# Second attention of a two-layer block: order of GpSimd's first work and of the third batch's blend

**Trace summary.** The page is one execution under the profiler, slowest core; times in us unless marked ns, Lnnn a source line. Parts: engine busy times, 40 slices in busy tenths (PEclk is TensorE's granted clock), DMA queues, the critical chain, the costliest instruction groups (busy, mean ns, idle before and its releaser), DMA issues. The chain is left out here.

```text
span 550.1 us, 13850 instructions
## 1 busy us (share of the span) xinstructions
PE 410.6 (75%) x5066; PEld 304.1 (55%) x5066; DVE 380.5 (69%) x921; ACT 260.5 (47%) x547; POOL 300.9 (55%) x557
## 2 busy tenths in 40 slices
PE   4756989999877512899999528888888877675763
PEld 4334556666545511799999404555565554453542
DVE  3246476777876688368776326588888789899972
ACT  1134566656554213566655304666676677332210
POOL 2685477666523622776763366466777224547332
PEclk9978999999997555799999756999999999898985
DMA  7695000000000420133343100000000000000000
GB/s 203 232 330 225 3 1 4 1 0 1 3 2 2 154 76 12 58 87 77 84 73 59 39 10 14 17 21 22 16 10 18 3 1 1 2 10 11 20 19 20
DMA packets 22156, 26.71 MB, mean 49 GB/s; under 512 B 3296, under 2 KB 17520, under 8 KB 21712
## 3 DMA queue, kind: packets, MB, share of 16 engines
q1 hardware_dynamic: 18512, 20.54, 11.5%
q0 software_dynamic: 2496, 5.12, 4.5%
q10 hardware_dynamic: 1088, 0.26, 0.2%
HBM read 17.73 MB, written 8.18 MB: 47 GB/s over the span
## 5 line engine op out<-in xcount | busy, mean ns | idle before, releaser
L1723 POOL DMA_INDIRECT e_rows_in<-modulated_rows,e_token_i x46 | 49.5, 1077 | 36.6 <-DVE e_token_i L1842 20.4
L1121 DVE TENSOR_REDUCE b_nmax<-b_gu 128x4 f32<-128x512 f32 x64 | 43.4, 679 | 19.4 <-PE b_gu L1382 19.4
L1284 ACT ACTIVATE b_prob<-b_prob 128x512 f32<-128x512 f32 x64 | 40.5, 633 | 31.7 <-DVE b_prob L1123 31.6
L1960 ACT ACTIVATE e_hid<-e_H,b1T 128x256 f32<-128x256 f32 x92 | 36.1, 477 | 29.5 <-PE e_H L2054 29.5
L1236 ACT COPY b_pT<-b_T 128x512 f32<-128x512 f32 x64 | 37.3, 583 | 25.5 <-PE b_T L1391 25.4
L1391 PE MATMUL b_T<-con,b_prob 128*128 128x128 f32 x256 | 41.5, 286 | 10.5 <-ACT b_pT L1236 10.5
L1391 PEld LDWEIGHTS b_T<-con,b_prob 128*128 128x128 f32 x256 | 29.7, 145 | 32.3 <-issue 16.4
L509 POOL COPY a_V<-a_vtok 32x128 f32<-32x128 f32 (+1 forms) x128 | 36.9, 288 | 18.5 <-ACT a_gz L712 13.4
L1123 DVE TENSOR_TENSOR b_prob<-b_gu,b_nmax 128x512 f32<-128x512 f32 x64 | 44.3, 692 | 2.2
L741 ACT ACTIVATE a_prob<-a_prob 128x512 f32<-128x512 f32 x48 | 30.3, 631 | 27.0 <-DVE a_prob L593 26.6
L1602 POOL DMA_INDIRECT pair_rows<-expert_rows,place x32 | 33.9, 1058 | 14.0 <-issue 7.3
(11 more groups left out here) (358 smaller groups left out, 1128.9 us busy)
## 6 DMA issues: line engine op xcount, KB each, us to landing
expert_rows<-e_y SPq DMA_DIRECT2D x23, 128.0 KB, 1.8
rows<-modulation SPq DMA_DIRECT2D x1, 2048.0 KB, 9.9
w<-in_L_ffn_W SPq DMA_DIRECT2D x1, 2048.0 KB, 15.5
expert_rows<-w SPq DMA_DIRECT2D x1, 2048.0 KB, 7.0
gates<-modulation SPq DMA_DIRECT2D x2, 512.0 KB, 4.8
e_rows<-modulation SPq DMA_DIRECT2D x1, 1024.0 KB, 4.7
out<-x SPq DMA_DIRECT2D x8, 128.0 KB, 1.8
x<-in_L_attn_x SPq DMA_DIRECT2D x1, 896.0 KB, 9.0
```

Source lines behind the costliest of these rows:

```text
L1121: link(nc.vector.tensor_reduce(mx, s3, AX, ALU.max))
L1284: nc.scalar.activation(prob[:, k % 4, :], prob[:, k % 4, :], ACT.Exp).then_inc(s_prob, 1)
L1723: nc.gpsimd.indirect_dma_start(rows_in[j % NX][:, t, :], None, m["h_dram"], bass.IndirectOffsetOnAxis(token_i[:, 2 * j + t:2 * j + t + 1], 0),
L1960: nc.scalar.activation(hid[j % 2][:, c, :], bankH[2 * (j % 2) + c // 2][:, SLOTS * (c % 2):SLOTS * (c % 2) + SLOTS], ACT.Gelu_apprx_tanh, ...
```

**Timings so far.**

| what | value |
|---|---|
| time, median of 3 runs | 554.58 us (552.97 to 556.09) |
| profiled execution | 551.9 us, its span 550.1 us |
| busy: TensorE, VectorE, GpSimd, ScalarE | 75%, 69%, 55%, 47% of the span |
| granted TensorE clock, mean | 0.884 |
| first clearing of the second attention on GpSimd | starts at 306.88 us |
| the two clearings of Kz, then the copy of fetch indices of batch 1 | 307.38 us, then 308.12 us |
| keys and queries of batch 0 copied out by ScalarE | 310.07 us, 0.59 us long |
| last of four fetches of batch 1 | starts at 313.22 us, 1.00 us on GpSimd |
| blend of batch 1 on VectorE; gate on GpSimd | 315.80 us; 317.08 us |
| stores of expert rows | 1.8 us from issue to landing |

**Task.**

```python
def second_half(x, ...):                       # x: [8, 256, 128]
    x = x + gb * _L0_ffn_ref(h, ...)           # experts: sum of two expert rows, each times its share
    h = _layernorm(x) * (1 + ca) + sa          # modulated per batch
    x = x + ga * _L1_attn_ref(h, Wq, Wk, Wv, Wo)
    ...

def _L1_attn_ref(x, Wq, Wk, Wv, Wo):           # 16 heads of 8, windows of 64 queries, 128 keys
    q, k, v = ...                              # x @ W.T, split in heads
    scores = einsum("bhnqd,bhnkd->bhnqk", qb, k2) * scale, masked
    p = softmax(scores)
    return einsum("bhnqk,bhnkd->bhnqd", p, v2) @ Wo.T
```

**Change tried.** GpSimd's list at the start of the second attention: the wait for the expert rows and the fetches of batch 1 come ahead of the four clearings (they stood behind them). The keys of batch 0 are spread right behind the clearings, ahead of the gate and normalisation of batch 1; they were spread behind both, in slot 2 of the round before batch 0. On VectorE the blend of batch 2 moves from slot 1 of batch 0 to slot 3, and its statistics from slot 3 to slot 5. All later batches keep their slots. The computation is the same.

```diff
--- before.py
+++ after.py
@@ -1044,7 +1044,7 @@
             def slot(b, k, par):
                 if k == 0 and b == LASTB:
                     modulate(0)
-                if k == 2 and has(b + 1, 0, B):
+                if k == 2 and 0 <= b < B - 1:
                     spread_keys(b + 1, 1 - par)
                 if k == 2 and has(b, 0, B - 2):
                     mix_rows(nc, pool, link, m, b + 2)
@@ -1063,13 +1063,14 @@
                 if k == 7 and has(b - 2, 0, B - 1):
                     ff_rstd(nc, pool, m, b - 2)
 
+            pool.wait_ge(m["loads"]["fill"], 16 * (4 + 3))
+            gather_rows(nc, pool, link, m, 1)
             nc.gpsimd.memset(yg[:], 0.0).then_inc(s_attended, 1)
             nc.gpsimd.memset(fyg[:], 0.0).then_inc(s_x, 1)
             for k in range(2):
                 last = nc.gpsimd.memset(Kz[k][:, :, 0:PAD], 0.0)
             link(last)
-            pool.wait_ge(m["loads"]["fill"], 16 * (4 + 3))
-            gather_rows(nc, pool, link, m, 1)
+            spread_keys(0, 0)
             mix_rows(nc, pool, link, m, 1)
             normalise(1)
             for b in range(-1, B):
@@ -1168,11 +1169,11 @@
                         step_x(i, 0)
                 if has(b, 0, B):
                     softmax_shift(NU * b + k, b, k)
-                if k == 1 and has(b, 0, B - 2):
+                if k == (1 if b else 3) and has(b, 0, B - 2):
                     combine_rows(nc, dve, link, m, b + 2)
                 if k == 3 and has(b - 2, 0, B):
                     gate_y(b - 2)
-                if k == 3 and has(b, 0, B - 2):
+                if k == (3 if b else 5) and has(b, 0, B - 2):
                     stats_of(b + 2)
                 if k == 6 and has(b - 2, 0, B - 1):
                     statistics(b - 2)
```

**After the run.** Faster: a run takes 0.73% less time than it did.

The kernel takes 550.48 us (median of 15 runs, 547.46 to 552.71) against 553.47 us before (15 runs, 550.72 to 556.09): a ratio of 0.9927, 95% interval 0.9907 to 0.9947, so 2.9 to 5.1 us less. (This ratio isn't that of the two medians, which lie 2.99 us apart, 0.9946.) The forecast was 550.4 us, from a start of 554.58 us, the median of the first three runs.

What follows compares the result with a forecast made beforehand. A serial chain, not a busy engine, was taken to bind at the second attention's start: fetch, blend, gate, statistics, normalisation, keys, scores. 7.3 - 2.6 - 0.5 gave 4.2 us gained, so 550.4 us, range 547.3 to 553.2.

Steps and rivals of the forecast that it cites:

- the first unit comes 7.3 us earlier, at the landing of the fetches: Start of second attention: clearings and keys fill batch 1's landing time; VectorE reaches the first unit about 320.0, not 327.24.
- the fetches gain nothing by standing ahead of the clearings: GpSimd, batch 1: fetches can't start before 307.9, when expert rows land; index copy already started at 308.12; next to nothing gained.
- the gate of batch 1 slips by 0.3 to 0.4 us: GpSimd, second attention's start: clearings and keys after the fetches end near 317.3, so the gate comes 0.3 to 0.4 us later.
- 0.5 us for all slipped work: Term of the sum: 0.5 us subtracted from the 7.3 us local gain for slipped work.
- batch 3's fetch lands late: Batch 3's fetches follow batch 2's normalisation (339.5 against 340.54 before) and land near 347.1; VectorE is ready at 344.5.
- its blend moves by 3.4 us: VectorE, batch 3: the blend moves only from 350.49 to 347.1, 3.4 us, though preceding units run about 6 us early.
- 2.6 of the 7.3 us go in that wait: Term of the sum: 2.6 us subtracted from the 7.3 us local gain for batch 3's late fetch.
- the slack of 1.69 us before the statistics of batch 3: VectorE idled 1.69 us between batch 3's blend and statistics; partly recovered, leaving later units 4.2 us early.
- the sum of 4.2 us: Total predicted gain: 7.3 us local gain, less 2.6 for the late fetch, less 0.5 for slipped work.
- holds VectorE little: Batch 2's fetch starts at 323.6, lands near 331.2; with its blend behind slot 3, VectorE hardly waits.
- behind batch 3 the rhythm is unchanged: Second attention after batch 3's blend and statistics: later units 4.2 us early, time per batch as before.
- strongest way to no gain: Fetch chain paces every batch; only 0.9 us from batch 3's earlier index copy remains: 553.7 us, no change (within 0.5%: 0.19).

**Why the time came out as forecast, and which terms of the forecast were off.**

Times here count from the first matrix product of the second attention (306.92 us in the trace before, 310.59 after). Unit n is slot n mod 8 of batch n div 8 and starts with VectorE's maximum; its lead is how much earlier it starts than before. The index copy is GpSimd's short copy ahead of a batch's four fetches.

**Main cause.** Spreading the keys of batch 0 while the fetches of batch 1 land starts the softmax 7.30 us earlier, and blending batch 2 two slots later keeps that lead alive; the fetches of batch 3 then take about half of it. From unit 20 to unit 59 the units ran 3.2 to 4.0 us early, most of them 3.8 to 3.9, and unit 59 3.84 us. In the traces, one of each kernel, both parts are needed: with the keys' place alone the lead at unit 59 was 0.79 us, with the slots alone 0.05 us, with both (and the clearings left ahead of the fetches) 4.18 us. The times bear this out for the keys: with both parts that kernel took 549.91 us, with the slots alone 554.54, against 553.94 before. For the slots they leave it open: the keys alone took 551.44 us, 2.5 us less than before by the medians, and the intervals of this kernel and of the one with both parts overlap (ratios 0.9927 to 0.9986 and 0.9884 to 0.9951). That the fetches of batch 3 take the rest is shown by the kernel whose blend of batch 3 waited for no fetch: its lead was 7.00 us, and it took 546.9 us against 553.94 before.

**Why either part alone gives little in the traces.** Batch 3's blend stands behind two chains, and starts with the later one: VectorE's own list up to unit 9, and the fetch, about 7.7 us from the index copy (31.83) to the blend (39.51), which can't start before batch 2 is normalised. Before, VectorE was the later one: blend at 43.57, no wait. The keys alone moved the fetch (index copy from 33.62 to 31.44) but VectorE came only at 42.00, since units 2 and 3 had stood behind the blend of batch 2 for 8.22 us. The slots alone moved VectorE (unit 9 from 42.24 to 38.30) but pushed the fetch from 33.62 to 35.93, and the blend stayed at 43.60. Only together do both move, VectorE to 35.5 and the fetch to 39.5.

What the moved slots give in the traces came together with a higher clock of TensorE. Over about the same work, units 4 to 7, the granted clock was 0.68 from 32 to 40 before, with the blend of batch 2 in slot 1, and 1.00 from 24 to 32 after, with it in slot 3 (the third number from the end). VectorE waited 3.50 us for the scores of unit 8 before and 1.60 us after:

```profile
338.92:346.92 8.00, 7.23 (x100) 5.75 (x108) 5.25 (x8) 4.57 (x9) 5.73 (x8) 0.68 0.10 27
...
347.83 0.69 DVE L1121 TENSOR_REDUCE b_nmax<-b_gu 128x4 f32<-128x512 f32 x1 [3.50 <-PE b_gu L1382]
```

```profile
334.59:342.59 8.00, 5.59 (x100) 4.00 (x107) 6.99 (x16) 5.02 (x9) 4.49 (x10) 1.00 0.01 2
...
343.46 0.69 DVE L1122 TENSOR_REDUCE b_nmax<-b_gu 128x4 f32<-128x512 f32 x1 [1.60 <-PE b_gu L1383]
```

The way from unit 4 to unit 8 took 8.89 us before and 9.12 with the keys alone, but 7.70 after and 7.71 with the slots alone. No run separates the clock from the order of the work here.

**Forecast: the first unit comes 7.3 us earlier, at the landing of the fetches.** Right: 20.32 to 13.02. The keys fill time in which GpSimd waited for the blend of batch 1.

**Forecast: the fetches gain nothing by standing ahead of the clearings, and the gate of batch 1 slips by 0.3 to 0.4 us.** Right, with a slip a little larger: the index copy started at 1.16 instead of 1.20, held by the last store of expert rows, and the gate slipped from 10.16 to 10.64, 0.48 us. With the clearings first again it was at 10.26 and the lead at unit 59 0.34 us larger, where the sum had put 0.5 us for all slipped work.
The Trainium skill, "DMA: Bandwidth & Descriptors", section "Anatomy of one DMA — SWDGE (gpsimd) path", puts the cost of a GpSimd DMA at about 2.0 us plus bytes over 436 GB/s, which for the 64 KB of one such fetch is an estimate of 2.15 us. The trace has 2.53 us from the start of GpSimd's work on the last fetch of batch 1 (316.85) to the blend that it releases (319.38), 1.00 of it GpSimd's own; the estimate by the Trainium skill is near, and the measured 2.53 us counts.

**Forecast: batch 3's fetch lands late, its blend moves by 3.4 us, and 2.6 of the 7.3 us go in that wait.** The mechanism was right, both sizes were off. The index copy came 1.79 us earlier than before (33.62 to 31.83), not 1.0 (340.54 to 339.5 us of the trace before), since the statistics of batch 2, though two slots later, started at 27.82 instead of 29.60; so the blend moved by 4.06 us. And the lead ahead of it was larger, 8.04 us at units 8 and 9 and not about 6: the units behind batch 2's blend were 6.1 to 6.9 us early, though VectorE stood idle 5.56 us for its fetch (2.61 before), and at unit 8 the shorter wait for scores added 1.9 us. The wait of 3.90 us, with a slower start of the blend, took 4.1 us of it (8.04 to 3.91 at unit 10).

**Forecast: the slack of 1.69 us before the statistics of batch 3 brings part of it back, to 4.2 us.** The slack was taken at the statistics, which moved from 49.03 to 43.35, 5.68 us, more than the blend's 4.06. But it brought the units nothing that lasted: the lead was 3.91 us at unit 10, ahead of it, and 3.84 at unit 59. The units right behind didn't follow: TensorE, idle 3.08 us behind the late units, was then granted 0.58 of its clock; before, in the same stretch, it had 1.00. Windows of 8 us from 40 to 48, before and then after (the granted clock is the third number from the end):

```profile
346.92:354.92 8.00, 6.60 (x114) 4.18 (x106) 6.26 (x12) 5.79 (x11) 2.51 (x5) 1.00 0.03 8
```

```profile
350.59:358.59 8.00, 5.12 (x27) 2.29 (x28) 5.79 (x14) 3.08 (x6) 4.17 (x9) 0.58 0.01 2
...
352.76 0.61 PE L1374 MATMUL b_gu<-maskb,identb 128*128 128x512 bf16 x1 [3.08 <-DVE b_prob L1124]
...
354.62 2.01 PE L1383 MATMUL b_gu<-b_Kz,b_KQ 32*64 32x512 f32 x16
```

One set of scores then takes 2.01 us instead of 1.11, and the lead at unit 12 was 3.64, at unit 16 3.21 us. From unit 20 it was back at 3.86. So the sum of 4.2 us measured 3.84 us.
The Trainium skill, "TensorE: Matmul & The Clock Gate", section "What's actually happening", says that a gate sets TensorE's clock to 1.2 or 2.4 GHz by how busy the engine has lately been; the trace agrees, with 0.58 behind the idle stretch and scores at 2.01 and 1.11 us.

**What the forecast left out.** It named only costs of the two moved slots ("holds VectorE little", later statistics) and gave them no share of the gain. Undone, they take 3.4 us of 4.2 away in the traces: without them only 0.79 us of lead is left. By the medians (551.44 and 549.91 us) they are worth 1.5 us, with overlapping intervals. The sum came out near the result because it followed units and fetches with the slots moved; as an account of which part pays, it was incomplete.

**How much of the hit was luck.** The 550.4 us against 550.48 agree more closely than the parts do. The forecast started from 554.58 us, 1.1 us above the 553.47 of 15 runs, and took 4.2 us off, where the two medians differ by 2.99 us; by the medians these two errors cancel. (The ratio of 0.9927 gives 4.0 us, and its interval, 2.9 to 5.1, holds the 4.2.) Within the sum, the lead ahead of batch 3's fetch was taken too small (7.3 in the sum and about 6 in its text, 8.04 measured) and the wait for the fetch too small as well (2.6, measured 3.9 to 4.1 us), which cancels in part.

**Forecast: behind batch 3 the rhythm is unchanged.** Right from unit 20 to unit 59, but for single units. At unit 60 the lead drops from 3.84 to 2.26 us. Two windows of 4 us each over about the same work, from 140 in the trace before and then, as the units are about 4 us early, from 136 after, show what changed:

```profile
446.92:450.92 4.00, 1.51 (x13) 1.06 (x10) 3.58 (x8) 1.60 (x4) 0.21 (x1) 1.00 0.02 4
450.92:454.92 4.00, 3.96 (x91) 3.01 (x94) 3.86 (x8) 3.81 (x9) 0.54 (x1) 1.00 0.00 0
```

```profile
446.59:450.59 4.00, 1.68 (x13) 1.23 (x12) 3.42 (x8) 1.44 (x3) 0.38 (x1) 1.00 0.00 0
450.59:454.59 4.00, 3.80 (x73) 3.13 (x73) 3.01 (x5) 3.43 (x9) 0.00 (x0) 0.57 0.02 4
```

TensorE is busy less than half of the first window in both (1.51 and 1.68 us of 4), and stands idle 2.09 us before and 2.08 us after at its end, but only after the change is its clock then lower, 0.57. VectorE then waits 1.62 us for a product of TensorE; before, it did not wait there:

```profile
455.29 0.43 DVE L1138 TENSOR_TENSOR b_yg<-b_J,rows 128x256 f32<-128x256 f32 x1 [1.62 <-PE b_J L1368]
```

The same drop of about 1.5 us stands in the three traces with a lead of 3.8 us or more, and in none of the other three. Whether it belongs to the lead, to the moment at which the idle stretch falls, or to chance can't be told from one trace of each kernel; it stays open. By its end the trace is 2.87 us ahead of the one before, counted from the start of the second attention; the measured gain is 2.9 to 5.1 us.

**Forecast's strongest way to no gain: the chain of fetches paces every batch, so that 0.9 us is left.** It doesn't. The chain held VectorE at batch 3 only as long as the lead was larger than the fetch allowed; after that it stayed between 3.2 and 4.0 us over 40 units.

**What to carry to other kernels.**

A piece of work that starts a pipeline (here the keys of the first batch) belongs ahead of the work in its engine's list that waits for a transfer to land (here the gate of batch 1), if its own inputs are ready by then: that was worth 7.3 us at the first unit. Whether it would also pay ahead of the issue of the fetches wasn't tried. But ask next which in-order list and which transfer meet again behind it; here the lead lasts only if the next blocking wait (the blend of batch 2) is moved behind work that is ready, and it is cut at the first fetch whose start has not moved as far (1.8 us against 8.0). A list is not made faster by turning two entries round when the first of them is already held by something else, as the fetches were by the last store.

**What the runs showed of the hardware.**

VectorE's two-input blend of 128x128 took 0.85 us for two beside GpSimd's spreading of keys (after, at 319.92, spreading from 319.14 to 321.11) and 0.61 us for two without it (after, at 335.23):

```profile
319.92 0.85 DVE L1616 SCALAR_TENSOR_TENSOR blend<-pair_rows,share,blend 128x128 f32<-128x128 f32 x2
...
335.23 0.61 DVE L1616 SCALAR_TENSOR_TENSOR blend<-pair_rows,share,blend 128x128 f32<-128x128 f32 x2
```

So the move of the keys under the landing of batch 1 makes that blend 0.24 us longer (0.61 before), and the spreading 0.1 us (1.97 instead of 1.86). Before, the blend of batch 2 met the spreading of keys and took 0.85 us (at 333.11). The profiled executions also differ by up to 3.7 us in when they reach the second attention (306.92 to 310.59), about as much as the whole gain; without a common zero the traces of this change would have hidden it.
